# Decay differences of a Mamba-2 block: eight heads per VectorE instruction, the guard as an absolute value on ScalarE

**Trace summary.** The page is one execution under the profiler, slowest core; times in us unless marked ns, Lnnn a source line. Parts: engine busy times, 40 slices in busy tenths (PEclk is TensorE's granted clock), DMA queues, the critical chain, the costliest instruction groups (busy, mean ns, idle before and its releaser), DMA issues.

```text
span 536.3 us, 7055 instructions; the slowest of 8 cores (530.7 to 536.3 us)
## 1 busy us (share of the span) xinstructions
PE 466.9 (87%) x2206; PEld 372.1 (69%) x2206; DVE 453.9 (85%) x758; ACT 327.4 (61%) x565; POOL 350.9 (65%) x246
## 2 busy tenths in 40 slices
PE   2969969896999969996999889996999699997674
PEld 2638658784888758884887668775888488775551
DVE  1698699969996999979996999699997999898852
ACT  4536547754965757674875676575765496746420
POOL 5554456865777657864976667865886588855541
PEclk9988979999799989999999989997999989999878
DMA  8936443275146435365327524464328414412200
GB/s 222 318 95 150 146 119 101 91 240 154 44 119 191 144 119 137 81 198 154 93 86 214 148 71 137 128 207 116 105 78 233 152 48 128 128 57 78 71 28 20
DMA packets 24596, 69.00 MB, mean 129 GB/s; under 512 B 3216, under 2 KB 3744, under 8 KB 23152
## 3 DMA queue, kind: packets, MB, share of 16 engines
q1 hardware_dynamic: 24144, 67.95, 43.3%
q10 hardware_dynamic: 288, 0.52, 0.4%
q0 software_dynamic: 128, 0.09, 0.2%
HBM read 68.22 MB, written 0.33 MB: 128 GB/s over the span
## 4 chain that ended last, share of the span: by engine, by line
DVE 42%; PE 34%; issue 10%; POOL 6%; ACT 6%; DMA 2%; SPq 0%; POOLq 0%; DVEq 0%; ACTq 0%
DVE dec L871 12%; DVE conv L826 11%; PE bank L323 9%; PE bank L325 9%; PE bank L324 9%; DVE hdl L853 6%; DVE hin L842 3%; POOL wgl L1110 3%; PE bank L414 3%; DVE sg L978 2%; POOL wcl L1103 2%; DMA rawc<-w_tiles 2%; ACT conv L616 2%; DVE ysv L906 1%; DVE ygl L912 1%
## 5 line engine op out<-in xcount | busy, mean ns | idle before, releaser
L826 DVE SCALAR_TENSOR_TENSOR conv<-bank,ctab,conv 128x511 f32<-128x511 f32 (+3 forms) x240 | 169.4, 706 | 40.9 <-ACT conv L616 34.3
L323 PE MATMUL bank<-hTh,wch 128*128 128x512 f32 (+1 forms) x324 | 136.3, 421 | 40.2 <-DVE conv L826 38.4
L1103 POOL TENSOR_TENSOR wcl<-rawc,wch 128x512 fp32r<-128x512 f32 x81 | 108.2, 1336 | 84.8 <-ACT wch L586 84.1
L325 PE MATMUL bank<-hTh,wcl 128*128 128x512 f32 (+1 forms) x324 | 130.6, 403 | 0.0
L324 PE MATMUL bank<-hTl,wch 128*128 128x512 f32 (+1 forms) x324 | 130.3, 402 | 0.0
L323 PEld LDWEIGHTS bank<-hTh,wch 128*128 128x128 f32 x324 | 65.3, 202 | 60.4 <-issue 46.5
L616 ACT ACTIVATE conv<-bank,ctab 128x512 f32<-128x512 f32 x80 | 59.8, 747 | 57.7 <-PE bank L325 57.7
L1110 POOL TENSOR_TENSOR wgl<-rawg,wgh 128x1024 fp32r<-128x1024 f32 x32 | 79.5, 2486 | 19.5 <-ACT wgh L593 19.5
L1115 POOL TENSOR_TENSOR wol<-rawo,woh 128x1024 fp32r<-128x1024 f32 x30 | 72.9, 2430 | 19.0 <-ACT woh L602 17.9
L324 PEld LDWEIGHTS bank<-hTl,wch 128*128 128x128 f32 x324 | 65.7, 203 | 13.6 <-issue 1.7
L325 PEld LDWEIGHTS bank<-hTh,wcl 128*128 128x128 f32 x324 | 65.5, 202 | 13.7
(11 more groups left out here) (144 smaller groups left out, 801.7 us busy)
## 6 DMA issues: line engine op xcount, KB each, us to landing
rawc<-w_tiles SPq DMA_DIRECT2D x81, 256.0 KB, 3.2
rawg<-w_gate SPq DMA_DIRECT2D x32, 512.0 KB, 5.5
rawo<-w_out SPq DMA_DIRECT2D x32, 512.0 KB, 4.3
dec<-cs_scr SPq DMA_DIRECT2D x8, 1024.0 KB, 9.1
dec<-lora_a SPq DMA_DIRECT2D x1, 1024.0 KB, 10.3
ysv<-lora_b SPq DMA_DIRECT2D x1, 1024.0 KB, 14.8
weff<-ffn_w SPq DMA_DIRECT2D x1, 1024.0 KB, 14.8
sg<-x ACTq DMA_DIRECT2D x2, 256.0 KB, 6.3
```

The source lines that it names most:

```text
L323: nc.tensor.matmul(out_, wh, xh, start=first, stop=False)
L325: return nc.tensor.matmul(out_, wl, xh, start=False, stop=last)
L826: V.scalar_tensor_tensor(out=o, in0=i, scalar=tab(g, w + TAPS - 1 - s), in1=o, op0=ALU.mult, op1=ALU.add).then_inc(done, 1)
L1103: G.tensor_tensor(wcl[:, m % NW].rearrange("p k n -> p (k n)"), rawc[:, m % NRAW, :], wch[:, m % NW].rearrange("p k n -> p (k n)").bitcast ...
```

**Old kernel.**

- time, median of 3: 544.77 us (542.18 to 546.7)
- the profiled execution's span, slowest core: 536.3 us
- spans of the eight cores: 530.7 to 536.3 us
- busy: PE / DVE / POOL / ACT: 466.9 / 453.9 / 350.9 / 327.4 us
- chain that ended last: DVE 42%, PE 34%, issue 10%, POOL 6%, ACT 6%
- L871 (log decay): 69.7 us busy, x128, 12% of the chain

**Reference program.**

```python
def segsum(x):                      # x: log decay per token, all values negative
    ...
    s = jnp.cumsum(jnp.where(m1, xe, 0.0), axis=-2)
    return jnp.where(m2, s, -jnp.inf)
...
A_cs = jnp.cumsum(Ac, axis=-1)      # Ac = -exp(A_log) * dt, chunks of 128 tokens
L = jnp.exp(segsum(Ac))             # exp(A_cs[i] - A_cs[j]) for i >= j, else 0
M = jnp.einsum('bcihn,bcjhn->bcijh', Ch, Bh) * jnp.transpose(L, (0, 2, 3, 4, 1))
Y_diag = jnp.einsum('bcijh,bcjhp->bcihp', M, hc)
```

**Modification.** One subtraction for eight heads, then Abs and Exp of its negative.

The per-head subtraction with its minimum becomes one subtraction of a broadcast operand for eight heads (128x1024), without the minimum. ScalarE then takes the absolute value in place, waits for it, and takes Exp with scale -1. Where the difference is negative (the entries that the mask keeps), -|d| is d; where it is positive, -|d| stays below 0, as the minimum did, and the mask makes the product zero.

```diff
-        cbd, dm, dex, mm = (sem(n) for n in "cbd dm dex mm".split())
+        cbd, dm, dab, dex, mm = (sem(n) for n in "cbd dm dab dex mm".split())
...
             def decay(g, h):
                 act.wait_ge(dm, 2 * g + h + 1)
                 o = dec[:, h * HH * P:(h + 1) * HH * P]
-                nc.scalar.activation(o, o, ACT.Exp).then_inc(dex, 1)
+                nc.scalar.activation(o, o, ACT.Abs).then_inc(dab, 1)
+                act.wait_ge(dab, 2 * g + h + 1)
+                nc.scalar.activation(o, o, ACT.Exp, scale=-1.0).then_inc(dex, 1)
...
             def log_decay(g, h):
 
                 dve.wait_ge(ld_dec, 16 * (g + 1))
-                for j in range(HH):
-                    k = h * HH + j
-                    o = dec[:, k * P:(k + 1) * P]
-                    ins = V.tensor_scalar(o, o, tmq[:, F_CS, g * HPG + k:g * HPG + k + 1], 0.0,
-                                          ALU.subtract, ALU.min)
-                ins.then_inc(dm, 1)
+                k = g * HPG + h * HH
+                o = dec[:, h * HH * P:(h + 1) * HH * P].rearrange("p (h n) -> p h n", h=HH)
+                V.tensor_tensor(o, o, tmq[:, F_CS, k:k + HH].unsqueeze(2).to_broadcast([P, HH, P]),
+                                ALU.subtract).then_inc(dm, 1)
```

**Effect.** Run time went down by 2.8%.

| | before | after |
|---|---|---|
| time, median of 5 runs | 544.77 us (542.18 to 546.7) | 530.78 us (525.87 to 534.6) |
| span of the profiled execution, slowest core | 536.3 us | 527.7 us |
| busy VectorE / ScalarE on that core | 453.9 / 327.4 us | 415.7 / 340.9 us |
| chain: VectorE / TensorE / ScalarE | 42 / 34 / 6% | 27 / 32 / 17% |

The ratio is 0.972 (95% interval 0.9651 to 0.9789). It leaves out two of the five executions of the kernel after, in which one die ran slower at a lower clock; the other three have a median of 529.55 us. On another chip the same pair gave 524.4 against 539.4 us, 0.973 (0.971 to 0.9749).

The account below looks back on a forecast made before the run. The prediction took VectorE to set the pace at the log decay: 5.0 us gained minus 2.5 for Abs per group, 20 us in eight, 18 with a smaller last group, giving 527 us, 8 in 10 between 515 and 541.

Parts of the forecast that it names:

- What bounds the kernel there: Second half of a group's log decay: VectorE sets the pace, busy 8.89 of 8.96 us while TensorE is busy 6.58.
- VectorE's gain, 5.0 us per group: Subtraction at the log decay: VectorE gets back 4 to 6 us per group, 5.0 likely.
- sixteen times 272 ns, 4.4 us: Old subtraction in a group: sixteen instructions of at least 272 ns take 4.4 us; the group shows 8.8 us.
- one mean for both: New subtraction halves: 1.67 us each in the mean, waits included; two cost 3.3 us.
- Abs, 2.5 us per group given back: ScalarE before Exp: two Abs of 1.07 us plus waits give back about 2.5 us, as ScalarE's chain then holds VectorE.
- the 0.4 us foreseen for waits between dependent ones: ScalarE at the decay: some 0.4 us of waits between dependent instructions, on top of the two Abs.
- The net, 2.5 us per group: Each group: 5.0 us gained by VectorE minus 2.5 given back for Abs, so 2.5 us net.
- No further table load: ScalarE at the decay: Abs and Exp run back to back without a table load between them, so none more expected.
- TensorE's 53.45 us of a group cap the gain near 5 us per group: Whole group: TensorE is busy 53.45 of 58.61 us, which caps the gain near 5 us per group.
- The sum, 18 us: Whole kernel: 2.5 us per group, 20 us in eight groups, less for the last, gives 18 us.
- less for the last group: Last group: it gains less because its tail differs, taking the sum from 20 to 18 us.
- The other side: Long instruction and GpSimd delay each other, VectorE gains only 2 us, second table exchange costs 2.6: about 552 us; slower 0.07.

**Why the prediction held, and which of its terms were off.**

The main cause, shown: VectorE loses time to GpSimd at the boundaries between its instructions, and the change removed fourteen boundaries per group. With Abs left in, eight instructions per half took 1.0289 of the kernel before, two 1.0106, one 0.973. When GpSimd's two overlapping instructions were cut to one column, the untouched rows of eight fell from 4.9 and 4.1 us to 1.66 each.

- **What bounds the kernel there.** The prediction named VectorE, with TensorE idle beside it in the same stretch. Right: a group fell from 58.6 to 56.3 us as VectorE's busy time fell from 52.9 to 47.6, and TensorE's wait for VectorE's taps of the convolution, 4.13 us in the group read, fell to 0.74.
- **VectorE's gain, 5.0 us per group.** Measured: the halves went from 4.91 + 4.08 = 9.0 us to 1.22 + 3.16 = 4.4, so 4.6. The size held, its make-up didn't. The prediction priced the undisturbed work at sixteen times 272 ns, 4.4 us. Records of short instructions overlap: eight undisturbed take 1.66 us, so the work is 3.3 us before and 2.4 after. Only 0.9 us of the gain is work, 3.7 are waits. The prediction gave the new halves one mean for both; in most groups one never waits and the other always does, once.
- **Abs, 2.5 us per group given back.** Measured 2.0: leaving Abs out of the changed kernel took a group from 56.3 to 54.3 us and the kernel from 0.973 to 0.9364 of the base; adding Abs to the old one took a group from 58.6 to 60.6 us and the kernel to 1.0242. The two instructions add 2.1 us; the 0.4 us foreseen for waits between dependent ones isn't there (with no table load between them, Exp begins 0.04 us after Abs ends). The prologue of the kernel before had shown it already, with 0.03 us between its Abs and its Exp. The prediction's reason was that VectorE is then held at the decay. Added to the old kernel, Abs does that: VectorE's wait for Exp grew from 4.3 to 17.6 us over the kernel. In the changed kernel that wait is as long (16.8 us), but TensorE is now held by the Silu behind the decay as well, 1.83 us in most groups, and that part was not foreseen.
- **What Abs gives VectorE.** The prediction had no such term. With Abs, the product of the decay with C·B takes 1.23 us, with one subtraction per half, with two and with eight; without Abs it takes 1.67, in the old kernel and in the changed one. Two of them per group make 0.9 us of VectorE's busy time. That Abs moves the product to where GpSimd no longer holds it up fits these times; no run isolates it.
- **The net, 2.5 us per group.** Measured 2.3 in most groups. The gain was put 0.4 us too high and the price 0.5, which nearly cancel; that the net came so close is in part luck.
- **No further table load.** Right: one before Exp and one before Silu in each group, 1.28 us each, as before. The Trainium skill, "ScalarE: Activation LUTs", section "Table sets: the hidden batching unit", says that cheap functions such as abs are part of every set; the trace agrees, Abs runs at once on either side of the switch.
- **TensorE's 53.45 us of a group cap the gain near 5 us per group.** Too low a cap: with GpSimd's two instructions cut a group took 52.8 us, with TensorE busy 51.8. Its 53.45 us of before were at a mean clock of 0.97, with 0.78 in the stretch that ends TensorE's long wait; with the two instructions cut, it was 1.00 over both groups read.
- **The sum, 18 us.** The measured medians differ by 14.0 us on one chip and 15.0 on another. On core 7 the seven steps from group to group took 410.4 us before and 399.7 after, 10.7 less, where 7 x 2.3 = 16 were to be had: two steps of 59.2 us took back 5.8 (below), and the first step gave only 1.3, for in the first group the two halves went from 1.66 + 4.76 to 1.22 + 2.32 us, 2.9 less. The term "less for the last group" was mis-sized too: from its first half to the end of the span went 67.2 us before and 63.1 after, 4.1 less, more than any step gave.
- **The other side**, a long instruction that holds GpSimd up in turn and a second table exchange, 552 us: the first half is real (GpSimd's 2.39 us became 3.47), but GpSimd idles 1.27 us before the next but one of its instructions, so the delay went no further; the second didn't come.

The exclusive turn is in the Trainium skill, "SBUF — State Buffer", section "Who interferes with whom": a VectorE instruction with two SBUF inputs and a GpSimd one that reads SBUF share a port, and whoever issues first keeps it for the whole instruction. The trace agrees: where VectorE's long subtraction began 0.02 us ahead of GpSimd's it took an undisturbed 1.22 us, and where GpSimd's began 0.33 us ahead it took 3.16. The same section lets tensor_scalar contend only through its two-port mode. No run here shows which mode the old rows ran in; rows of eight of either form waited alike, 4.91 and 4.99 us.

**What to carry to other kernels.**

Before pricing a row of short VectorE instructions by their records, look for its undisturbed duration in the trace, and for GpSimd's instructions beside it: the waits between them can be larger than the work. One long instruction has no gap in which to lose its turn, though it still waits for a GpSimd instruction that began first (3.16 us instead of 1.22). Ask of each wait removed who waits instead, and whether that engine has slack. Work moved to an idler engine costs in full when it stands in a chain there: ScalarE was busy 61% of the span before the change, and Abs cost 12.5 us in the old kernel and 20 in the changed one.

**What the runs showed of the hardware, unexpected.**

The 1.83 us wait of TensorE for Silu is followed by a lower clock in some groups and not in others. Core 7 of the kernel after, two groups, each from 4 us ahead of the end of that wait. Columns: us, busy us (instructions) of TensorE, its weight loads, VectorE, ScalarE and GpSimd, granted clock, DMA share, GB/s.

```profile
248.94:252.94 4.00, 2.18 (x10) 1.51 (x9) 3.16 (x4) 3.97 (x6) 1.84 (x3) 1.00 0.01 2
252.94:256.94 4.00, 4.00 (x31) 3.52 (x31) 3.17 (x5) 4.00 (x8) 3.01 (x2) 1.00 0.28 72
```

```profile
305.26:309.26 4.00, 2.17 (x11) 1.50 (x9) 3.16 (x4) 3.97 (x6) 1.83 (x3) 1.00 0.00 0
309.26:313.26 4.00, 4.00 (x21) 3.49 (x22) 3.17 (x5) 4.00 (x8) 3.00 (x2) 0.66 0.26 70
313.26:317.26 4.00, 4.00 (x18) 3.48 (x17) 3.53 (x6) 1.19 (x3) 3.13 (x2) 0.50 0.57 197
317.26:321.26 4.00, 4.00 (x12) 3.21 (x11) 3.88 (x9) 1.98 (x5) 1.28 (x1) 0.56 0.60 180
321.26:325.26 4.00, 4.00 (x19) 3.28 (x18) 2.85 (x4) 1.93 (x4) 3.94 (x4) 1.00 0.05 18
```

TensorE is equally busy ahead of both. In the second the granted clock is 0.50, the lower of the two levels (1.2 GHz), for some 10 us, and that group takes 59.2 us instead of 56.3. On the first chip one or two of the seven steps on each core were longer in this way. On the second chip three of the eight cores had none. Without Abs, none of the eight cores had such a group, and TensorE waited for Silu 3.1 us at most in the whole kernel. Why one group falls and its neighbour with the same wait doesn't stays open.

In the first chip's profiled run of the kernel after, cores 2 and 3 also had stretches at a mean clock of 0.81 while TensorE was busy without a gap. Most of their groups took about 57.4 us where the others' took 56.3; over the whole span their mean clock was 0.92, against 0.95 to 0.97 on the others. On the second chip these cores ran at 0.966. No run isolates that.
